# Strided attention and a gated feed-forward on eight cores: the first two tiles taken together, the first queries computed ahead, more projection matmuls at a head's start, and row loads on GpSimd's queue

## The chip, the cores and the metric

One Trainium2 chip, 8 cores. Each core works on one batch element with the same program and exchanges nothing with the others. The metric is the device time of the slowest core in microseconds (us); lower is better.

## The reference

```python
xn = layernorm(x)                                    # x: [8, 4096, 1024], f32
# attention: 16 heads of 64; query i sees key j if j % 4 == 0 or |i - j| <= 8
q, k, v = xn @ q_w, xn @ k_w, xn @ v_w
a = softmax(where(allowed, (q * sigmoid(us)) @ k.T / 8, -inf)) @ v
attn = a @ o_w + o_b
# feed-forward with a one-row shift
xp = shift_down_by_one(xn)
xr, xk = mu_r*xn + (1-mu_r)*xp, mu_k*xn + (1-mu_k)*xp
ffn = sigmoid(xr @ W_r.T) * (square(relu(xk @ W_k.T)) @ W_v.T)
return x + attn + ffn
```

## The kernel before

A core's 4096 rows are cut into 8 tiles `t` of 512 rows, each of 4 blocks `f` of 128 rows (block 0 holds the rows whose number is a multiple of 4, so its keys are the strided ones). The work has two stages.

**Projection stage.** For each tile: VectorE (DVE) takes the statistics of a block and normalizes it (lines 469 to 483), TensorE transposes it (755 to 762), DVE copies it into `xnT` (485 to 500). TensorE then runs groups of 8 matmuls of 512 columns, each group into one of PSUM banks 2 to 7 in turn (`group`, 764; a group waits until the bank of six groups earlier is evacuated, 180): 8 groups of keys, 8 of values, 8 of the feed-forward's keys (weights `wfk`, input `xk`), then 16 alternating between `wfr` with `xr` and `wfv` with `kact`. DVE makes `xk` and `xr` (542 to 552), the squares `kact` of ScalarE's (ACT) rectified output (559 to 563), and the gated sum (573, 578). GpSimd (POOL) adds the bias to a second load of the rows (426) and stores the sum to `y_scr` (430). SyncE (SP) loads the rows, loads them again, and stores `xnT`, keys and values to scratch tensors, in one hand-written order (280 to 303). The five weight matrices are loaded and cast by POOL's queue at the start (411 to 418): `k_w` in two halves once the third block of rows is there, then `v_w`, `wk_t`, `wr_t`, `wv_t`. Before the feed-forward's last 16 groups of tile 0 TensorE waits for both `wr_t` and `wv_t` (806 to 809).

**Attention stage.** First TensorE computes the queries of tile 0 (8 groups, 927 to 929), evacuated by DVE (584). Then come 64 pairs `p` of heads, 8 for each tile. A pair has 9 score steps (`KINDS`, 20): each writes a double bank of PSUM (0 to 5 in turn), ACT exponentiates it (747, 749), and TensorE later weighs the values with it (`weigh`, 887, into bank 6). Two pairs are a period of 9 batches of two steps. A batch issues its two score steps (after `e_done` of the step before, 939), then items of `WORK` (27): a number is that many matmuls of the work beside, a tuple is a weighing. A head is weighed by 8 matmuls, starting at strided group 0 (items `(0, 0)`, `(0, 5)`, `(1, 0)` and `(-1, 5)`, in batches 2, 4, 6 and 0). It can start only after DVE has copied the head before it out of bank 6, in two copies (598, 601).

The work beside is that of projections and outputs, called fills: a fill is one group of 8 matmuls into bank 7, the next tile's queries (847) or the output projection of the tile before (850). `pair_fills` (212) gives each pair two fills, a period four. Fill `n` waits until fill `n-1` is evacuated (835). DVE takes a query fill by a scaling (584) and an output fill by adding the rows loaded from `y_scr` (590), and POOL stores a block once both its halves are added (456 to 461). The rows come from `load_rows` (349), on SP's queue, at places in SP's loop over the pairs (396 to 401): blocks 0 and 1 of the previous tile at pair 2, block 2 at pair 5, block 3 at pair 6, each after the store that used its buffer. The same queue carries the sums and inverses (357 to 381), bands of keys and values, queries swapped between partition halves (330) and the next `xnT` (404).

Of the kernel before, what the change touches and what calls it, by code (L numbers as in the profile page):

```python
# [14 lines left out]
NT = S // 512  # L15
# [11 lines left out]
WORK = ((5, (-1, 5), (-1, 6), (-1, 7)), (3, (-1, "bo"), (-1, 8)), (5, (0, 0), (0, 2)), (3, (0, 3), (0, "be"), (0, 4)),  # L27
        (5, (0, 5), (0, 6)), (3, (0, 7), (0, "bo"), (0, 8)), (5, (1, 0)), ((1, 2), (1, 3), 1), (2, (1, "be"), (1, 4)))
# [16 lines left out]
def build_nc():  # L45
# [52 lines left out]
    xnT = B[:, 12416:16512]  # L98
    xk = B[:, 16512:20608]
# [15 lines left out]
    qw = [wfr[:, 6144 + i * 512: 6144 + (i + 1) * 512] for i in range(4)]  # L115
# [25 lines left out]

    c_ld, us_ld, ob_ld = sem("c_ld"), sem("us_ld"), sem("ob_ld")
# [34 lines left out]
    def group_bank(n):  # L177
        return 2 + n % 6

    def group_evacuated(n):  # L180

        t, j = divmod(n, 40)
        if j < 8:
            return k_evac, 8 * t + j + 1
        if j < 16:
            return v_evac, 4 * t + (j - 8) // 2 + 1
        if j < 24:
            return relu_done, 8 * t + j - 16 + 1
        if j % 2 == 0:
            return sig_done, 8 * t + (j - 24) // 2 + 1  # L190
        return gate_done, 8 * t + (j - 24) // 2 + 1

# [19 lines left out]
    def pair_fills(p):  # L212

        t, pr = divmod(p, 8)
        if t == 0:
            return [q_fill(1, 2 * pr), q_fill(1, 2 * pr + 1)] if pr < 4 else []
        if t == NT - 1:
            return [o_fill(t - 1, j) for j in ((), (), (), (), (0, 1), (2, 3), (4, 5), ())[pr]]
        first = q_fill(t + 1, 2 * pr) if pr < 4 else o_fill(t - 1, 2 * pr - 8)
        return [first, first + 1]  # L220

    def fill_bank(n):
        return 6 + n % 2 if n < 8 else (n % 6 if n >= NFILL - 10 else 7)
# [24 lines left out]
    def x_buffer(n):  # L248

        return x2[0] if n == 3 else xin[n if n < 3 else (n - 4) % 3]  # L250

    def x_loaded(n):
        return (x2_ld[0], 16) if n == 3 else (x_ld[n if n < 3 else (n - 4) % 3], 16)

    def x_count(n):

        return 16 if n <= 3 else 16 * ((n - 4) // 3 + 2)

    def sync_program(sp):
        sp.dma_start(out=ident[:], in_=ident_h).then_inc(c_ld, 16)  # L260
        for n in range(4):
            sp.dma_start(out=x_buffer(n), in_=x[n * 128:(n + 1) * 128, :]).then_inc(*x_loaded(n))
        sp.dma_start(out=mu_sb[:], in_=mu).then_inc(c_ld, 16)
        sp.dma_start(out=tiny[:, 0:1], in_=us).then_inc(us_ld, 16)
        sp.dma_start(out=obrep[:], in_=o_b).then_inc(ob_ld, 16)
        def load_x(n):
            if 4 <= n < 7:
                sp.wait_ge(xn_done, n - 3)
            elif n >= 7:
                sp.wait_ge(xn_done, n - 2)  # L270
# [9 lines left out]
        for t in range(NT):  # L280
            if t + 1 < NT:
                for n in range(4 * t + 4, 4 * t + 7):
                    load_x(n)
            sp.wait_ge(xT_evac, 4 * (t + 1))
            sp.dma_start(out=xnT_scr[t], in_=xnT[:]).then_inc(xT_st, 16)
            if t + 1 < NT:
                load_x(4 * t + 7)
            load_again(4 * t)
            load_again(4 * t + 1)
            sp.wait_ge(k_evac, 8 * (t + 1))  # L290
            sp.dma_start(out=ktc_scr[:, :, t * 384:(t + 1) * 384],
                         in_=ktcst[:].rearrange("p (i w) -> p i w", i=8)).then_inc(k_st, 16)
# [4 lines left out]
                         ).then_inc(kw_ld, 16)  # L297
            for f in range(1, 4):
                sp.wait_ge(v_evac, 4 * t + f + 1)
                sp.dma_start(out=v_rows[t, f - 1], in_=vst[f - 1]).then_inc(v_st[f - 1], 16)  # L300
            if t + 1 < NT:
# [21 lines left out]
        load_again(4 * NT - 2)  # L323
# [4 lines left out]
        load_again(4 * NT - 1)  # L328

        def swap_queries(p):  # L330
# [3 lines left out]
            if p >= 4:  # L334
# [8 lines left out]
        sp.dma_start(out=xnq[:], in_=xnT_scr[1]).then_inc(xq_ld, 16)  # L343
        sp.wait_ge(y_done, 8 * NT)
# [3 lines left out]

        def load_rows(t, f):
            if t == NT - 1 and f >= 2:  # L350
                sp.wait_ge(fill_ps, q_fill(NT - 1, 7) + 1)
            elif 2 * t + f // 2 >= 1:
                sp.wait_ge(o_st[f % 2], 16 * (2 * t + f // 2))
            r = 4 * t + f
            sp.dma_start(out=y_buffer(t, f), in_=y_scr[r * 128:(r + 1) * 128, :]).then_inc(y_loaded(t, f)[0], 16)
# [27 lines left out]
        for p in range(NPAIR):  # L383
# [12 lines left out]
            if t >= 1:  # L396
                if pr == 2:
                    load_rows(t - 1, 0)
                    load_rows(t - 1, 1)
                elif pr in (5, 6):  # L400
                    load_rows(t - 1, pr - 3)
            if pr == 4 and t + 2 < NT:
                sp.wait_ge(fill_ps, q_fill(t + 1, 7) + 1)
                sp.dma_start(out=xnq[:], in_=xnT_scr[t + 2]).then_inc(xq_ld, 16)
        load_rows(NT - 1, 2)
        load_rows(NT - 1, 3)
        load_rows(NT - 1, 0)
        load_rows(NT - 1, 1)

    def gpsimd_program(gp):  # L410
        gp.wait_ge(x_ld[2], 16)
# [4 lines left out]
        for i, (dst, src) in enumerate(((wv, v_w), (wfk, wk_t), (wfr, wr_t), (wfv, wv_t))):  # L416
            gp.dma_start(out=dst.rearrange("p (i m) -> p i m", i=8),
                         in_=src.rearrange("(i p) m -> p i m", p=128)).then_inc(w_ld[i], 16)
        gp.memset(vs[:].rearrange("p (k w) -> p k w", w=65)[:, :, 64:65], 1.0)
        gp.memset(B[:, 31872:34992].rearrange("p (k w) -> p k w", w=65)[:, :, 64:65], 1.0)  # L420
        gp.memset(onesf[:], 1.0).then_inc(ones_set, 1)
# [10 lines left out]
        for t in range(NT):  # L432
            if t == NT - 1:
# [5 lines left out]
                for i in range(3):  # L439
# [15 lines left out]
                     in_=o_w.rearrange("(i p) m -> p i m", p=128)).then_inc(wo_ld, 16)  # L455
        for t in range(NT):
            for j in range(1, 8, 2):
# [3 lines left out]
                gp.dma_start(out=out[r * 128:(r + 1) * 128, :], in_=y_buffer(t, f)).then_inc(y_stored(t, f)[0], 16)  # L461
        for f in range(4):
            gp.wait_ge(*y_stored(NT - 1, f))

    def vector_program(v):
# [19 lines left out]
        def take_transposed(n):  # L485
            t, c = divmod(n, 4)
            v.wait_ge(xT_ps, n + 1)
            if c == 0 and t >= 1:
# [10 lines left out]
            v.tensor_copy(xnT.rearrange("p (i w) -> p i w", i=8)[:, :, c * 128:(c + 1) * 128],  # L499
# [13 lines left out]
        take_transposed(3)  # L513
        v.wait_ge(us_exp, 1)
# [5 lines left out]
        v.wait_ge(c_ld, 32)  # L520
        v.tensor_scalar(mum1[:], mu_sb[:], -1.0, None, ALU.add).then_inc(mu_done, 1)
        v.wait_ge(mu_done, 1)
        for t in range(NT):
            more = t + 1 < NT
            n1 = 4 * (t + 1)
            if more:
                statistics(n1)
                statistics(n1 + 1)
                statistics(n1 + 2)
            v.wait_ge(xT_evac, 4 * (t + 1))  # L530
            if t >= 1:
                v.wait_ge(fv_ps, 8 * t)
            d3 = diff.rearrange("p (i w) -> p i w", i=8)
            x3 = xnT.rearrange("p (i w) -> p i w", i=8)
            f3 = xf3[t % 2].rearrange("p (i w) -> p i w", i=8)
# [3 lines left out]
            if more:  # L539
                normalize(n1)  # L540
            v.wait_ge(diff_done, 2 * (t + 1))
            for i in range(8):
                c = slice(i * 512, (i + 1) * 512)
                v.scalar_tensor_tensor(xk[:, c], diff[:, c], mum1[:, 8 + i:9 + i], xnT[:, c],
                                       ALU.mult, ALU.add).then_inc(xk_done, 1)
            if more:
                normalize(n1 + 1)
                statistics(n1 + 3)
            for i in range(8):
                c = slice(i * 512, (i + 1) * 512)  # L550
                v.scalar_tensor_tensor(xr[:, c], diff[:, c], mum1[:, i:i + 1], xnT[:, c],
                                       ALU.mult, ALU.add).then_inc(xr_done, 1)
            if more:
                normalize(n1 + 2)
                normalize(n1 + 3)
                take_transposed(n1)
                take_transposed(n1 + 1)
            v.wait_ge(xr_done, 8 * (t + 1))
            for m in range(8):
# [474 lines left out]
```

## Time and profile before

| | us |
|---|---|
| median of 3 runs | 1395.38 (1393.19 to 1397.66) |
| the profiled execution, its own time | 1392.55 |
| its span, slowest core (7) | 1391.0 |
| its span, fastest core (4) | 1370.1 |
| TensorE matmul busy | 1264.8 (91%) |
| VectorE, ScalarE, GpSimd busy | 691.5, 753.0, 123.3 |

The profile is of core 7. In the timeline views a row gives start, length, engine, line, operation, output and input tiles, count, and in brackets the idle time before it with what ended it; W and B are the two large tensors in which most buffers lie.

### The profile page before, as it was taken

The numbers are of one execution on the slowest core, as the hardware profiler recorded it, in microseconds if no ns is written. First come the engines' busy times: TensorE is split into PE (matmuls) and PEld (weight loads), VectorE is DVE, ScalarE is ACT, GpSimd is POOL, SyncE is SP. The second block draws the span as 40 slices with busy tenths as digits, with TensorE's granted clock in tenths as the row PEclk, the third lists the DMA queues.
The fourth block names the chain that finished last, engine by engine and source line by source line (L and its number), as shares of the span: only waits on it lengthen the run. The fifth ranks groups of instructions, "written<-read, shape, count | busy, mean of one in ns | idle before, by whom it ended". The sixth has DMA issues, their size and how long they took to land.

```text
span 1391.0 us, 21345 instructions; the slowest of 8 cores (1370.1 to 1391.0 us)
## 1 busy us (share of the span) xinstructions
PE 1264.8 (91%) x6920; PEld 527.6 (38%) x6920; DVE 691.5 (50%) x1045; ACT 753.0 (54%) x948; POOL 123.3 (9%) x113
## 2 busy tenths in 40 slices
PE   2669999999999999997979999899798999998886
PEld 1334444444444444442323333333333333333332
DVE  5515747474747383433445355444353554545452
ACT  1223333332424242413887868677677677888870
POOL 2101111111111111030000000000000000000000
PEclk9889999999999999999999999999999999999997
DMA  9984242424343342746224414524435144251252
GB/s 212 194 144 167 96 167 96 167 96 163 99 145 117 115 146 103 186 137 137 63 77 109 135 55 127 150 59 124 134 91 152 56 127 151 65 159 65 74 171 92
DMA packets 86041, 171.13 MB, mean 123 GB/s; under 512 B 15808, under 2 KB 42432, under 8 KB 83888
## 3 DMA queue, kind: packets, MB, share of 16 engines
q1 hardware_dynamic: 68400, 121.53, 30.0%
q0 software_dynamic: 17536, 48.24, 13.1%
q8 instruction: 61, 1.00, 0.3%
q14 instruction: 44, 0.36, 0.1%
HBM read 119.85 MB, written 55.13 MB: 126 GB/s over the span
## 4 chain that ended last, share of the span: by engine, by line
PE 81%; DMA 10%; issue 3%; DVE 2%; ACT 1%; SPq 1%; another core or an unknown queue 1%; POOL 1%; DVEq 0%; POOLq 0%; ACTq 0%
PE ps L769 38%; PE ps L898 16%; PE ps L847 8%; PE ps L850 7%; PE ps L883 4%; DMA B<-y_scr 4%; PE ps L880 4%; DMA W<-v_w 3%; PE ps L910 2%; DMA B<-x 1%; ACT W L749 1%; PE ps L873 1%; DVE obrep L601 1%; PE ps L760 1%
## 5 line engine op out<-in xcount | busy, mean ns | idle before, releaser
L749 ACT ACTIVATE W<-ps 128x1024 bf16<-128x1024 f32 x512 | 492.6, 1023 | 129.6 <-PE ps L884 80.3
L769 PE MATMUL ps<-W,B 128*128 128x512 bf16 x1536 | 339.2, 382 | 22.5 <-DMA W<-wv_t 11.3
L898 PE MATMUL ps<-W,vs 128*65 128x512 bf16 x1024 | 282.8, 383 | 32.2 <-DVE obrep L601 13.5
L769 PE MATMUL ps<-B,W 128*128 128x512 bf16 x1024 | 228.8, 382 | 8.7 <-DMA W<-k_w 8.7
L769 PEld LDWEIGHTS ps<-W,B 128*128 128x128 bf16 x1536 | 150.5, 98 | 205.8 <-issue 30.6
L850 PE MATMUL ps<-W 128*128 128x512 bf16 x512 | 135.1, 388 | 19.6 <-DVE B L590 19.0
L898 PEld LDWEIGHTS ps<-W,vs 128*65 128x65 bf16 x1024 | 94.0, 111 | 149.7 <-issue 103.8
L769 PEld LDWEIGHTS ps<-B,W 128*128 128x128 bf16 x1024 | 100.3, 99 | 128.4 <-issue 12.8
L847 PE MATMUL ps<-B,W 128*128 128x512 bf16 x512 | 133.6, 384 | 8.1 <-DMA B<-xnT_scr 5.3
L590 DVE TENSOR_TENSOR B<-ps,B 128x512 f32<-128x512 f32 x64 | 44.3, 692 | 167.1 <-PE ps L850 131.4
L727 ACT ACTIVATE B<-ps 128x512 f32<-128x512 f32 x64 | 38.2, 597 | 152.4 <-PE ps L769 144.0
L573 DVE TENSOR_TENSOR B<-B,ps 128x512 f32<-128x512 f32 x64 | 44.0, 687 | 119.1 <-PE ps L769 87.8
L426 POOL TENSOR_TENSOR B<-B,obrep 128x1024 f32<-128x1024 f32 x32 | 78.6, 2464 | 217.6 <-DMA B<-x 211.4
L601 DVE COPY obrep<-ps 1x512 f32<-1x512 f32 x128 | 87.9, 686 | 4.0
L881 PE MATMUL ps<-W,ktw 64*128 64x512 bf16 x256 | 87.8, 383 | 0.0
L598 DVE COPY B<-ps 64x512 f32<-64x512 f32 x88 | 60.1, 683 | 49.6 <-PE ps L898 48.9
L883 PE MATMUL ps<-W,ktw 64*128 64x512 bf16 x256 | 82.8, 384 | 0.3
L747 ACT ACTIVATE W<-ps 108x1024 bf16<-108x1024 f32 x64 | 65.3, 1021 | 30.8 <-PE ps L873 29.6
L461 POOL DMA_DIRECT2D out<-B x32 | 17.0, 533 | 723.8 <-DVE B L590 723.8
L720 ACT ACTIVATE B<-ps 128x512 bf16<-128x512 f32 x64 | 38.2, 597 | 75.2 <-PE ps L769 75.2
L850 PEld LDWEIGHTS ps<-W 128*128 128x128 bf16 x512 | 41.7, 99 | 97.2 <-issue 62.9
L847 PEld LDWEIGHTS ps<-B,W 128*128 128x128 bf16 x512 | 41.0, 98 | 83.9 <-issue 49.3
(75 smaller groups left out, 1058.7 us busy)
## 6 DMA issues: line engine op xcount, KB each, us to landing
B<-x SPq DMA_DIRECT2D x64, 512.0 KB, 5.4
y_scr<-B POOLq DMA_DIRECT2D x32, 512.0 KB, 3.4
B<-y_scr SPq DMA_DIRECT2D x32, 512.0 KB, 8.1
out<-B POOLq DMA_DIRECT2D x32, 512.0 KB, 2.9
B<-rec_scr SPq DMA_DIRECT2D x30, 512.0 KB, 6.9
xnT_scr<-B SPq DMA_DIRECT2D x8, 1024.0 KB, 9.8
B<-xnT_scr SPq DMA_DIRECT2D x8, 1024.0 KB, 10.0
B<-v_scr SPq DMA_DIRECT2D x30, 219.4 KB
```

Of the source, the lines that this page charges most:

```text
L426: gp.tensor_tensor(x2[r % 2], x2[r % 2], obrep[:], ALU.add).then_inc(ob_added, 1)
L598: v.tensor_copy(ua[p % 6][half, :], bank(6)[0:64, :]).then_inc(av_evac, 1)
L601: v.tensor_copy(den[p % 2][64 * h:64 * h + 1, :], bank(6)[64:65, :]).then_inc(den_evac, 1)
L747: a.activation(bp[p % 2][0:108, :], src[0:108, :], AF.Exp).then_inc(e_done, 1)
L749: a.activation(pbuf[place(p, k)], src, AF.Exp).then_inc(e_done, 1)
L769: inst = pe.matmul(bank(group_bank(n)), weights(i), moving(i), start=(i == 0), stop=(i == 7))
L847: inst = pe.matmul(bank(b), wq[:, i * 1024 + j * 128: i * 1024 + (j + 1) * 128], xnq[:, i * 512:(i + 1) * 512], start=(i == 0), stop=(i == 7))
L850: inst = pe.matmul(bank(b), attnT[t % 2][:, i * 512 + f * 128: i * 512 + (f + 1) * 128], wo[:, i * 1024 + half * 512: i * 1024 + (half + 1 ...
L880: pe.matmul(bank(b), keys[lower, 0:128], q[lower, :], start=True, stop=True)
L881: inst = pe.matmul(bank(b + 1), keys_w[upper, :], qw[p % 4][upper, :], start=True, stop=True)
L883: pe.matmul(bank(b), keys_w[lower, :], qw[p % 4][lower, :], start=True, stop=True)
L898: inst = pe.matmul(bank(6)[0:65, :], vs[:, w:w + 65], moving, start=(g + i == 0), stop=(g + i == 7))
```

## The change

- **First two tiles together.** The order of groups is now: keys of tile 0 (transposes of blocks 4 to 7 between its last four groups), keys of tile 1, values of tiles 0 and 1, then the feed-forward of tile 0 and that of tile 1; tiles 2 to 7 as before. Tile 1's transposed rows lie in `xnT1` (the later half of `vs`), its differences in `diff1` (in `kts`), its keys to be stored in the place of `xr`; rows 4 to 7 are loaded at once into the place of `wfv`. There is one `xk`, one `xr` and one `kact` still: `xr` of tile 1 is written when the last group of tile 0's feed-forward is done (`fv_ps`). POOL starts the weights when the sixth block of rows is there (third before), and `wv_t` also waits for the first eight blocks to be normalized.
- **Queries of tile 0 ahead.** Their 8 groups stand in the last tile, between the feed-forward's keys and its last 16 groups, in banks 2 to 7 in turn.
- **Work beside.** Matmuls of the fills by batch: 7, 1, 7, 1, 7, 1, 7, 0, 1 with four fills, where they were 5, 3, 5, 3, 5, 3, 5, 1, 2. Tile 0's periods have 3, 3, 2, 0 fills (4, 4, 0, 0 before). Periods with two fills spread them as 4, 0, 4, 0, 4, 0, 4.
- **Rows from GpSimd's queue.** `load_rows` is issued by POOL: after the store of a block, POOL waits for that store to land and loads the next block of that buffer.

```diff
-WORK = ((5, (-1, 5), (-1, 6), (-1, 7)), (3, (-1, "bo"), (-1, 8)), (5, (0, 0), (0, 2)), (3, (0, 3), (0, "be"), (0, 4)),
-        (5, (0, 5), (0, 6)), (3, (0, 7), (0, "bo"), (0, 8)), (5, (1, 0)), ((1, 2), (1, 3), 1), (2, (1, "be"), (1, 4)))
+WORK = (((-1, 5), (-1, 6), (-1, 7)), ((-1, "bo"), (-1, 8)), ((0, 0), (0, 2)), ((0, 3), (0, "be"), (0, 4)),
+        ((0, 5), (0, 6)), ((0, 7), (0, "bo"), (0, 8)), ((1, 0),), ((1, 2), (1, 3)), ((1, "be"), (1, 4)))
+BESIDE = {4: ((7, 1, 7, 1, 7, 1, 7, 0, 1), (0, 1, 2, 3)), 3: ((7, 1, 7, 1, 7, 1, 0, 0, 0), (0, 1, 2)),
+          2: ((4, 0, 4, 0, 4, 0, 4, 0, 0), (1, 3)), 0: ((0,) * 9, ())}
...
+    xnT1 = vs[:, 4160:8256]
+    diff1 = kts.rearrange("p (i w) -> p i w", i=8)[:, :, 512:1024]
...
         if t == 0:
-            return [q_fill(1, 2 * pr), q_fill(1, 2 * pr + 1)] if pr < 4 else []
+            return [q_fill(1, m) for m in ((0, 1), (2,), (3, 4), (5,), (6,), (7,), (), ())[pr]]
...
+        store_transposed(0)
+        store_transposed(1)
+        store_keys(0)
+        sp.dma_start(out=obrep[:], in_=o_b).then_inc(ob_ld, 16)
+        store_keys(1)
+        store_values(0)
+        load_again(0)
+        load_again(1)
+        store_values(1)
+        for n in range(8, 11):
+            load_x(n)
...
     def gpsimd_program(gp):
-        gp.wait_ge(x_ld[2], 16)
+        gp.wait_ge(*x_loaded(5))
...
+            if i == 3:
...
+                gp.wait_ge(xn_done, 8)
...
+        for i in range(2):
+            gp.wait_ge(y_st[i], 16 * 2 * NT)
+        load_rows(0, 0)
+        load_rows(0, 1)
         for t in range(NT):
+            if t == NT - 2:
+                load_rows(NT - 1, 2)
+                load_rows(NT - 1, 3)
             for j in range(1, 8, 2):
                 gp.wait_ge(fill_evac, o_fill(t, j) + 1)
...
                 gp.dma_start(out=out[r * 128:(r + 1) * 128, :], in_=y_buffer(t, f)).then_inc(y_stored(t, f)[0], 16)
+                if t < NT - 1:
+                    load_rows(t + f // 2, (f + 2) % 4)
...
+        differences(0)
+        mix_keys(0)
+        differences(1)
+        mix_receptance(0)
+        v.wait_ge(xr_done, 8)
+        for m in range(8):
+            square(0, m)
+        gate(0, 0)
+        mix_keys(1)
+        for f in range(1, 4):
+            gate(0, f)
+        statistics(8)
+        statistics(9)
+        statistics(10)
+        normalize(8)
+        normalize(9)
+        mix_receptance(1)
+        statistics(11)
+        v.wait_ge(xr_done, 16)
+        for m in range(8):
+            square(1, m)
...
+            if not more:
+                pe.wait_ge(wq_ld, 16)
+                pe.wait_ge(xq_ld, 16)
+                for m in range(8):
+                    group(t, 40 + m, lambda i: wq[:, i * 1024 + m * 128: i * 1024 + (m + 1) * 128],
+                          lambda i: xnq[:, i * 512:(i + 1) * 512]).then_inc(fill_ps, 1)
...
-        pe.wait_ge(wq_ld, 16)
+        pe.wait_ge(kw_ld, 16 * NT)
+        scores(0)
         pe.wait_ge(sig_done, 8 * NT - 1)
         pe.wait_ge(gate_done, 8 * NT - 1)
-        for n in range(8):
-            for _ in fill(n):
-                pass
...
+        scores(1)
```

## Rows read from the trace of the kernel before

**Rows 1.** Windows: busy time and count of each engine, granted clock, DMA share, GB/s.
```profile
800.00:900.00 100.00, 93.21 (x548) 34.89 (x549) 50.81 (x77) 72.94 (x76) 2.66 (x5) 0.98 0.41 114
```
**Rows 2.** Timeline of TensorE, core 7, 0 to 170 us.
```profile
28.49 16.88 PE L769 MATMUL ps<-B,W 128*128 128x512 bf16 x64 [8.70 <-DMA W<-k_w]
...
99.94 29.11 PE L769 MATMUL ps<-W,B 128*128 128x512 bf16 x128 [11.27 <-DMA W<-wv_t]
128.89 13.98 PE L769 MATMUL ps<-B,W 128*128 128x512 bf16 x64
```
**Rows 3.** Queues, 0 to 110 us (share of 16 engines), and an issue's landing time.
```profile
q0 software_dynamic: 6240, 10.49, 65.0%
q1 hardware_dynamic: 4160, 8.57, 26.5%
...
W<-wv_t POOLq DMA_DIRECT2D x1, 2048.0 KB, 83.9
```
**Rows 4.** Timeline of DVE, core 7, end of tile 0's feed-forward.
```profile
131.62 0.69 DVE L578 TENSOR_TENSOR B<-B 128x512 f32<-128x512 f32 x1 [0.54 <-DVE B L573]
```
**Rows 5.** Groups of instructions by line and shape: count, busy, mean ns, idle before.
```profile
L551 DVE SCALAR_TENSOR_TENSOR B<-B,mum 128x512 bf16<-128x512 bf16 x64 | 65.3, 1087 | 0.0
...
L544 DVE SCALAR_TENSOR_TENSOR B<-B,mum 128x512 bf16<-128x512 bf16 x64 | 43.1, 745 | 0.1
...
L472 DVE BATCH_NORM_STATS2 lnsml<-B 128x6 f32<-128x512 f32 x32 | 21.8, 680 | 11.5 <-DMA B<-x 11.1 <-DVE mum L521 0.2
```
**Rows 6.** Timeline of TensorE, core 7, from the last projections into the attention stage.
```profile
595.45 27.89 PE L769 MATMUL ps<-W,B 128*128 128x512 bf16 x128
623.18 3.62 PE L847 MATMUL ps<-B,W 128*128 128x512 bf16 x16
...
648.31 0.62 PE L880 MATMUL ps<-B,kts 64*128 64x512 bf16 x1
...
687.84 0.37 PE L880 MATMUL ps<-B,kts 64*128 64x512 bf16 x1 [0.16 <-issue]
...
707.26 0.37 PE L880 MATMUL ps<-B,kts 64*128 64x512 bf16 x1 [0.66 <-ACT W L749]
```
**Rows 7.** Timeline of DVE, core 7: the last gate.
```profile
626.94 0.68 DVE L573 TENSOR_TENSOR B<-B,ps 128x512 f32<-128x512 f32 x1
```
**Rows 8.** Waits of TensorE, 640 to 1360 us: total, times, longest.
```profile
PE ps L850 <- DVE B L590: 19.0, 5, 6.8
PE ps L898 <- DVE obrep L601: 13.5, 16, 1.8
```
**Rows 9.** Timeline of TensorE, core 7, the longest of those waits.
```profile
986.60 2.29 PE L850 MATMUL ps<-W 128*128 128x512 bf16 x5 [6.79 <-DVE B L590]
```
**Rows 10.** Timeline of SP, core 7: rows loaded for block 2.
```profile
788.79 0.39 SPq L355 DMA_DIRECT2D B<-y_scr  x1
```
**Rows 11.** Timeline of DVE, core 7: the addition that waits for them.
```profile
799.78 0.69 DVE L590 TENSOR_TENSOR B<-ps,B 128x512 f32<-128x512 f32 x1 [6.75 <-DMA B<-y_scr]
```
**Rows 12.** Timeline of POOL, core 7: the store of block 0, same tile.
```profile
780.68 0.54 POOL L461 DMA_DIRECT2D out<-B  x1 [139.06 <-DVE B L590]
```
**Rows 13.** DMA issues of the page: count, KB each, median us to landing.
```profile
B<-y_scr SPq DMA_DIRECT2D x32, 512.0 KB, 8.1
out<-B POOLq DMA_DIRECT2D x32, 512.0 KB, 2.9
```
**Rows 14.** Timeline of TensorE, core 7, one period with four fills.
```profile
840.11 0.37 PE L880 MATMUL ps<-B,kts 64*128 64x512 bf16 x1 [0.16 <-issue]
...
847.06 1.02 PE L898 MATMUL ps<-W,vs 128*65 128x512 bf16 x4 [0.17 <-issue]
...
858.06 0.39 PE L883 MATMUL ps<-W,ktw 64*128 64x512 bf16 x1
...
861.76 0.37 PE L880 MATMUL ps<-B,kts 64*128 64x512 bf16 x1 [0.16 <-issue]
```
**Rows 15.** Timeline of TensorE, core 5: the last weights.
```profile
103.79 30.48 PE L769 MATMUL ps<-W,B 128*128 128x512 bf16 x128 [11.85 <-DMA W<-wv_t]
```

More of the change, by code:

```diff
@@ new lines, in gate @@
+        def gate(t, f):
+            r = 4 * t + f
+            for half in range(2):
+                n = 8 * t + 2 * f + half
+                xh = x2[r % 2][:, half * 512:(half + 1) * 512]
+                v.wait_ge(sig_done, n + 1)
+                v.wait_ge(fv_ps, n + 1)
+                v.tensor_mul(sig[n % 2], sig[n % 2],
+                             bank(group_bank(t, 24 + 2 * (2 * f + half) + 1))).then_inc(gate_done, 1)
+                v.wait_ge(gate_done, n + 1)
+                v.wait_ge(ob_added, r + 1)
+                v.tensor_tensor(xh, xh, sig[n % 2], ALU.add).then_inc(y_done, 1)
@@ L762, in transposes, with group @@
             inst.then_inc(xT_ps, 1)
-        def group(n, weights, moving):
+        def group(t, j, weights, moving):
+            n = slot(t, j)
             if n >= 6:
@@ new lines, in values, with feed_keys @@
+        def values(t, f):
+            for half in range(2):
+                inst = group(t, 8 + 2 * f + half,
+                             lambda i: rows_T(t)[:, i * 512 + f * 128: i * 512 + (f + 1) * 128],
+                             lambda i: wv[:, i * 1024 + half * 512: i * 1024 + (half + 1) * 512])
+            inst.then_inc(v_ps, 1)
+        def feed_keys(t, m):
+            group(t, 16 + m, lambda i: wfk[:, i * 1024 + m * 128: i * 1024 + (m + 1) * 128],
+                  lambda i: xk[:, i * 512:(i + 1) * 512]).then_inc(fk_ps, 1)
@@ new lines, in feed_values @@
+        def feed_values(t, f):
+            for half in range(2):
+                w = slice(half * 512, (half + 1) * 512)
+                j = 24 + 2 * (2 * f + half)
+                group(t, j, lambda i: xr[:, i * 512 + f * 128: i * 512 + (f + 1) * 128],
+                      lambda i: wfr[:, i * 1024:(i + 1) * 1024][:, w]).then_inc(r_ps, 1)
+                if f == 0 and half == 0:
+                    pe.wait_ge(kact_done, 8 * (t + 1))
+                group(t, j + 1, lambda i: kact[:, i * 512 + f * 128: i * 512 + (f + 1) * 128],
+                      lambda i: wfv[:, i * 1024:(i + 1) * 1024][:, w]).then_inc(fv_ps, 1)
@@ L774, in tensor_program @@
+        pe.wait_ge(c_ld, 16)
         for n in range(4):
             transposes(n)
-        for t in range(NT):
+        pe.wait_ge(xT_evac, 4)
+        for m in range(8):
+            if m % 4 == 0:
+                pe.wait_ge(wk_ld[m // 4], 16)
+            keys(0, m)
+            if m >= 4:
+                transposes(m)
+        pe.wait_ge(xT_evac, 8)
+        for m in range(8):
+            keys(1, m)
+        pe.wait_ge(w_ld[0], 16)
+        for t in range(2):
+            for f in range(4):
+                values(t, f)
@@ new lines, in tensor_program @@
+        pe.wait_ge(w_ld[1], 16)
+        for t in range(2):
+            pe.wait_ge(xk_done, 8 * (t + 1))
+            for m in range(8):
+                feed_keys(t, m)
+            if t == 0:
+                pe.wait_ge(w_ld[2], 16)
+                pe.wait_ge(w_ld[3], 16)
+            pe.wait_ge(xr_done, 8 * (t + 1))
+            if t == 1:
+                transposes(8)
+                transposes(9)
+            for f in range(4):
+                feed_values(t, f)
+                if t == 1 and f == 1:
+                    transposes(10)
+                    transposes(11)
@@ L777, in tensor_program @@
+        for t in range(2, NT):
             more = t + 1 < NT
```

420 lines of the change are left out of this document (237 added, 183 removed).

## The prediction

> **What bounds the kernel now.** I read the windows first, then TensorE's timeline, then who it waits for. In the projection stage TensorE runs matmuls back to back; in the attention stage it is busy 93% of a stretch where ScalarE is busy 73% [rows 1]. So the time goes down only where TensorE stands or runs at the lower of its two clocks (1.2 against 2.4 GHz), and four places show that.
>
> First the start. Keys of tile 0 begin at 28.5 us; the feed-forward's last groups begin at 99.94, after 11.3 us of waiting for `wv_t` [rows 2]. Until then the DMA engines are full: of the first 110 us the weights' queue takes 65%, SP's 26.5% for 8.57 MB, which is 3.4 us for 1 MB [rows 3]. Tile 0's last sum then ends 3.4 us behind TensorE [rows 2, 4], and of DVE's work there a mixing of `xr` costs 0.74 to 1.09 us and a half block's statistics 0.68 [rows 5].
>
> Second the change of stages. The projections end at 623.2, the second batch of scores starts at 648.31 [rows 6]. Between them stand 64 query matmuls (13.9 us) and 11.2 us that are waits and slow matmuls. The last gate starts at 626.94 [rows 7], 4.4 us behind TensorE with its length.
>
> Third the rows of `y_scr`. TensorE waits 19.0 us in five places for the addition that evacuates a fill [rows 8], and the longest is followed by five matmuls in 2.29 us where about 1.2 is usual, the lower clock [rows 9]. The cause: block 2's rows are issued at 788.79, late in SP's order [rows 10], the addition waits 6.75 us for them [rows 11], though the buffer's store was issued at 780.68 [rows 12] and a store lands in 2.9 [rows 13].
>
> Fourth the head starts: a period lasts 21.65 us, and each has gaps where a head's weighing begins, as at 847.06 [rows 14].
>
> **The change, part by part.** All on core 7, span 1391.0.
>
> *Two tiles together.* Keys and values of tile 1 are 128 matmuls. At 27.73/128 = 0.217 us [rows 6] that is 27.7 us of work now done before `wv_t` is needed. TensorE would get there at 28.5 + 5 x 64 x 0.217 = 97.9, plus 3.0 for the lower clock at the start (64 matmuls took 16.9, not 13.9 [rows 2]), about 1.8 for four transposes and 1.7 for the copies of tile 1's last block: 104.4. But `wv_t` comes later. POOL's start of the weights, moved behind the sixth block, I cost at nothing: the loads of rows 4 to 7 fill the engines in its place. If that cover fails it costs up to 4 us. Ahead of `wv_t` SP now puts a second `xnT` (1.05 MB), keys (0.92) and values (0.80): 2.77 MB x 3.4 = 9.4 us. The rows of tile 2, queued without a wait behind tile 1's values at about 91 us, are 1.57 MB more, 5.3 us [rows 3]. So `wv_t` lands between 99.9 + 9.4 = 109.3 and 114.6; I take 113, nearer the upper end since SP reaches those loads some 20 us before. What remained from there to the end of the projections was 523.2 us [rows 2, 6]; it loses 27.7 and gains 13.9 for the queries put into it: 509.4.
>
> A new wait is added. `xr` of tile 1 may be written only when tile 0's feed-forward is done, and TensorE has just 64 matmuls (13.9 us) to hide it. On DVE's queue ahead of it stand: the last sum (3.4 us late), three blocks of statistics (six halves and their aggregates, 4.6), two normalizations (1.6), then eight mixings of 0.74 to 1.09, 5.4 to 8.7 with the overlap of each and the next taken out. `xr` is ready 15.0 to 18.3 us after tile 0, so TensorE stands 1.1 to 4.4. Behind it are one more block's statistics (1.6) and eight squares, which ScalarE's rectifying waits for two at a time, some 6 us; the first group that reads them would be due at 16.5 and starts at 23 to 26. Total wait 6.5 to 9.5; I take 9 with some slow matmuls after it. The bounds are 0 (if DVE catches up) and 15. The end of the projections is 113.3 + 509.4 + 9 = 631.7, 8.5 later than before.
>
> *Queries ahead.* The 11.2 us of waits between the stages shrink to the 4.5 by which the last gate is late, which nothing hides: second batch at 636.2 instead of 648.3. The queries' weights and rows have landed when the feed-forward's keys end, by up to 2 us; a late landing would cost that. **Gain 12.1** for the two parts; DVE's evacuations of the queries (0.75 each to a group's 1.73) stay hidden.
>
> *Rows from POOL's queue.* SP loses 32 issues; POOL, idle in this stage, gets them, and its next store waits behind the landing of the last one, 2.9 us where stores are 11 us apart. Block 2's load is issued at 780.7 + 0.5 + 2.9 = 784.1, 4.7 us earlier, also ahead of the inverses and the next `xnT` that SP issues meanwhile. With 8.1 us in the middle of the landings [rows 13] it lands at 792.2; the addition was ready at 793.0 [rows 11]. So the stall goes, with 0.8 us to spare. The 19.0 us of waiting and about 0.8 us of slow matmuls after each [rows 8, 9] are 23; I leave 1 for late landings: **gain 22**, bounds 8 and 23.
>
> That POOL's issue itself costs nothing more is read from its stores: 0.54 us each, with DVE copying all the time [rows 12]. The Trainium skill (SBUF — State Buffer, in "SBUF: two separate sides") says that a DMA issued from GpSimd waits for its descriptors while VectorE runs a two-port operation, some 3.1 us where 0.62 is usual. By that rule each of the 32 loads would come 2.5 us later and some of the stall would stay; the rows of the stores don't agree with it here.
>
> *Seven matmuls at a head's start.* In the period of rows 14 the starts in batches 2, 4 and 6 stand 0.34, 0.27 and 0.28 us after the last fill matmul, 0.9 in sum, while DVE makes its two copies; 2 x 0.217 = 0.43 more work covers each. But the matmuls come out of other batches. Batches 7 and 8 last 3.70 us (858.06 to 861.76) [rows 14] because ScalarE's four steps of 0.92 and its latencies fill them; they keep that length with two fill matmuls fewer, which lengthens the others by 0.43. Batch 1, with one fill matmul, falls to ScalarE's pace and gives back 0.2. **Gain 0.27 a period**, 25 periods of four fills: 6.8. Bounds 0 and 0.9 a period. The single bank 7 has to be emptied between a fill's eighth matmul and the next batch's first; that leaves 1.4 us for a DVE operation of 0.7.
>
> *Tile 0's and tile 7's fills.* A period without fills lasts 19.4 us (687.84 to 707.26), with latencies that cover two fills for nothing [rows 6]. Sixteen matmuls move there from tile 0's first two periods and eight are spread better in the last: about **2**, bounds 0 and 5.
>
> **Sum.** 1391.0 - 12.1 - 22 - 6.8 - 2 = 1348.1 on core 7. Core 7 had its weights early and its rows late; on core 5 `wv_t` came 3.9 us later [rows 15], and the slowest core will be of that kind: 1352.0. The profiled execution's own time was 1.5 above its span, and the median of the runs 2.8 above that: **1356**.
>
> **Rivals.**
> 1. *The serial `xr` and the loads eat the start.* The extra bytes cost 3.4 us/MB and the wait of tile 1 reaches its 15: the end of the projections is 8 us later, 1364. For it: DVE's queue at that point has no slack. Against: undisturbed mixings take 0.74.
> 2. *POOL's rows stay late.* The margin is 0.8 us, and POOL's loads share the engines with the same inverses and bands. If 12 to 14 of the 22 us remain: 1369. It decides once a load lands 0.8 us later than I have it. The Trainium skill's rule above (SBUF — State Buffer) belongs here; an estimate by its figures is 2.5 us later for each load, so waits of 1.7 us where block 2 is added and slow matmuls after them, some 12 us in all, 1368.
> 3. *Everything is covered.* `wv_t` lands as TensorE arrives (104.4, -8) and all 0.9 us a period is gained (-16): 1332; one of the two: 1340 to 1348.
> 4. *Slower.* One mechanism: bank 7. Before, the next fill began at least 1.1 us after the last one's end plus a long batch; now a fill ends one matmul into an odd batch, and an odd batch is short. If DVE, held by copies and scalings, empties the bank x us late, each of some 106 fills adds x. It decides from x = 0.38 (40 us in all), and at 0.5 the time is 1409. DVE is half idle in this stage [rows 1], which speaks against it.
> 5. *The change doesn't do what it says:* the fills are hidden either way, and only the rows count: 1395 - 22 = 1373.
>
> **How the numbers follow.** Forecast 0.50, rival 1 0.15, rival 2 0.12, rival 3 0.13, rival 4 0.04, rival 5 0.06. The range 1338 to 1373 takes in the forecast's own bounds (the head starts by 7 and 16, the landing by 4 and 8, the wait of tile 1 by 6 and 9, the rows by 14, not all on one side) and rivals 1 and 2; left out are 4, the far end of 3 and part of 5. A measurement of this kernel tells 0.3% (4.2 us) from no change. Faster by more: 0.95; within: 0.02; slower: 0.03.
>
> **What the profile after would show.** Right: no TensorE wait for `v_w`; a wait for `wv_t` of 5 to 10 us that ends near 113; in tile 1 two or three waits of 6 to 10 us in sum, released by lines that write `xr` and `kact`; second batch of scores near 636; waits of output fills for DVE under 3 us in sum; periods of 21.4; queries of tile 0 inside the last tile. Wrong: `wv_t` at 104 or less; loads of `y_scr` that still end a wait; periods over 21.6 or under 20.9; any sizeable wait for bank 7.

## The result, and the profile after

The changed kernel takes 1360.39 us at the median (1359.35 at the lowest), the kernel before took 1396.52 beside it: a ratio of 0.9747, 95% interval 0.972 to 0.9773, so 2.5% faster. Disturbed runs, one of each kernel here (without them the medians are 1359.85 and 1395.38) and one or two of four in experiments 2, 5, 8 and 10, are left out of every ratio, and where they lift a median the other runs are told. The profiled execution's own time is 1360.94 us, its slowest core (5) spans 1359.4, its fastest (0) 1350.5. The time lies 4.4 us above the forecast, but the steps that make it up did not all hold.

TensorE's timeline of the changed kernel, core 5, answers to [rows 2, 15]:

```profile
32.31 10.22 PE L943 MATMUL ps<-B,W 128*128 128x512 bf16 x40 [12.93 <-DMA W<-k_w]
...
106.77 15.72 PE L943 MATMUL ps<-B,W 128*128 128x512 bf16 x64 [13.74 <-ACT B L854]
122.32 27.79 PE L943 MATMUL ps<-W,B 128*128 128x512 bf16 x128
```

The waits for `v_w` and `wv_t` are gone: the last 128 matmuls start without one. Instead TensorE stands 13.7 us one step earlier, at the feed-forward's keys (106.77), and what it waits for is a bank that ScalarE has not emptied; after it the 64 matmuls take 15.7 us, not 13.9, at a granted clock of 0.89. Why ScalarE is late is in the chain of waits of core 5 and in its own timeline:

```profile
67.14 18.14 SPq L333
...
85.38 20.13 DMA v_scr<-B
...
105.60 1.03 ACT B L854
```

```profile
105.60 3.09 ACT L854 ACTIVATE B<-ps 128x1024 bf16<-128x1024 f32 x3 [21.80 <-DMA v_scr<-B]
```

SyncE takes 18.1 us to issue one small copy (line 333, the second copy of the keys, 128 KB). Only then does it issue the store of tile 0's values, which lands 20.1 us later. Tile 1's values go through the same buffers `vst`, so ScalarE waits 21.8 us for that store before it evacuates them, and their banks stay full. The queues of the first 110 us, answering to [rows 3], and the landing of the last weights:

```profile
q0 software_dynamic: 6240, 10.49, 66.3%
q1 hardware_dynamic: 6231, 11.22, 33.9%
...
W<-wv_t POOLq DMA_DIRECT2D x1, 2048.0 KB, 55.7
```

The two shares make 100%: SP moves 11.22 MB there, where it moved 8.57 before. `wv_t`, issued at 47.9, lands at 103.6. On core 7 it lands at 103.2, and SP's queue has moved only this much there by then:

```profile
q1 hardware_dynamic: 5480, 9.38, 30.7%
```

The waits of TensorE on core 5 from 100 to 180 us show tile 1:

```profile
PE ps L943 <- ACT B L854: 13.7, 1, 13.7
PE ps L943 <- DVE B L652: 4.7, 1, 4.7
PE ps L943 <- ACT B L863: 1.9, 1, 1.9
PE ps L933 <- DVE B L646: 0.7, 1, 0.7
```

The last three are tile 1's, 7.3 us in sum: from the last row up the mixing of `xr`, ScalarE's rectifying behind it, the squares. On core 7 the projections end here (answers to [rows 6]):

```profile
611.89 27.79 PE L943 MATMUL ps<-W,B 128*128 128x512 bf16 x128
639.61 0.39 PE L1090 MATMUL ps<-B,kts 64*128 64x512 bf16 x1
...
642.43 3.14 PE L1057 MATMUL ps<-B,W 128*128 128x512 bf16 x7 [2.21 <-DVE B L661]
...
645.82 0.38 PE L1090 MATMUL ps<-B,kts 64*128 64x512 bf16 x1
```

The second batch of scores comes at 645.82, where it came at 648.31. In the attention stage, the waits of TensorE on core 7 from 640 to 1360 us (answer to [rows 8]), then the page's issues (answer to [rows 13]) and POOL's timeline on core 5 (answer to [rows 10, 12]):

```profile
PE ps L1108 <- DVE obrep L752: 13.1, 13, 1.8
...
PE ps L1060 <- DVE B L677: 0.4, 1, 0.4
```

```profile
B<-y_scr POOLq DMA_DIRECT2D x32, 512.0 KB, 4.4
out<-B POOLq DMA_DIRECT2D x32, 512.0 KB, 3.3
```

```profile
776.61 0.54 POOL L538 DMA_DIRECT2D out<-B  x1 [126.05 <-DVE B L677]
780.17 0.53 POOL L524 DMA_DIRECT2D B<-y_scr  x1 [3.02 <-DMA out<-B]
```

The 19.0 us of waits for the additions are 0.4. A load of rows is issued 3.6 us after the store that frees its buffer, and lands 4.4 us later at the median, where it took 8.1 on SP's queue. Last a period, on core 5: the matmuls of line 1083 open the band step of a pair (answers to [rows 14]):

```profile
852.10 0.40 PE L1083 MATMUL ps<-B 64*128 64x128 bf16 x8
...
864.99 0.40 PE L1083 MATMUL ps<-B 64*128 64x128 bf16 x8
...
873.24 0.37 PE L1090 MATMUL ps<-B,kts 64*128 64x512 bf16 x1 [0.46 <-DVE B L677]
...
873.45 0.40 PE L1083 MATMUL ps<-B 64*128 64x128 bf16 x8
```

12.89 + 8.46 = 21.35 us, where it was 21.65. At each of 25 period starts TensorE now stands some 0.45 us, 11.3 us in all on core 7, and the view puts this down to the evacuation of a fill, as at 873.24. It is not bank 7: the step behind the wait writes banks 0 to 5 and waits for queries of a tile before, their swapped copy and `e_done`, of which ScalarE's `e_done` is the likely one. Batches 7 and 8 last 3.71 us (869.53 to 873.24), as forecast (3.70).

### The profile page after: what moved, and what is told of

Read it like the earlier page. It is cut to its first block, busy times and chain, and to the rows that moved or that the text cites. A ratio compares the mean times of both kernels' runs of the same rounds, so it can differ in the third digit from the quotient of the medians.

```text
span 1359.4 us, 21363 instructions; the slowest of 8 cores (1350.5 to 1359.4 us)
## 1 busy us (share of the span) xinstructions
PE 1251.8 (92%) x6920; PEld 537.0 (40%) x6920; DVE 694.2 (51%) x1045; ACT 750.0 (55%) x948; POOL 140.5 (10%) x146
## 4 chain that ended last, share of the span: by engine, by line
PE 83%; DMA 5%; DVE 4%; issue 3%; SPq 2%; ACT 1%; POOL 1%; DVEq 0%; POOLq 0%; ACTq 0%
PE ps L943 36%; PE ps L1108 16%; PE ps L1060 9%; PE ps L1057 8%; PE ps L1093 5%; PE ps L1090 5%; PE ps L1120 2%; DMA v_scr<-B 1%; SPq L333 1%; PE ps L1083 1%; DMA W<-k_w 1%; ACT W L922 1%; DMA B<-x 1%; DMA y_scr<-B 1%; PE ps L933 1%
## 5 line engine op out<-in xcount | busy, mean ns | idle before, releaser
L943 PE MATMUL ps<-W,B 128*128 128x512 bf16 x1472 | 323.5, 381 | 6.6 <-DVE B L652 4.7
L943 PE MATMUL ps<-B,W 128*128 128x512 bf16 x1024 | 228.8, 383 | 26.7 <-ACT B L854 13.7
L943 PEld LDWEIGHTS ps<-W,B 128*128 128x128 bf16 x1472 | 144.0, 98 | 180.8 <-issue 11.7
L943 PEld LDWEIGHTS ps<-B,W 128*128 128x128 bf16 x1024 | 100.3, 99 | 147.1 <-issue 31.7
L1108 PEld LDWEIGHTS ps<-W,vs 128*65 128x65 bf16 x1024 | 102.2, 112 | 107.3 <-issue 45.8
L1057 PE MATMUL ps<-B,W 128*128 128x512 bf16 x448 | 116.1, 382 | 3.5 <-DVE B L661 3.5
L920 ACT ACTIVATE W<-ps 108x1024 bf16<-108x1024 f32 x64 | 65.3, 1021 | 35.5 <-PE ps L1083 35.5
L1060 PEld LDWEIGHTS ps<-W 128*128 128x128 bf16 x512 | 46.0, 99 | 83.8 <-issue 43.2
L646 DVE SCALAR_TENSOR_TENSOR B<-B,mum 128x512 bf16<-128x512 bf16 x56 | 55.2, 1054 | 41.7 <-DMA ktc_scr<-B 41.7
L652 DVE TENSOR_TENSOR B<-B 128x512 bf16<-128x512 bf16 x64 | 35.1, 555 | 74.6 <-ACT B L863 74.3
```

What stands on the lines that cost most here:

```text
L920: a.activation(bp[p % 2][0:108, :], src[0:108, :], AF.Exp).then_inc(e_done, 1)
L943: inst = pe.matmul(bank(group_bank(t, j)), weights(i), moving(i), start=(i == 0), stop=(i == 7))
L1057: inst = pe.matmul(bank(b), wq[:, i * 1024 + j * 128: i * 1024 + (j + 1) * 128], xnq[:, i * 512:(i + 1) * 512], start=(i == 0), stop=(i == 7))
L1060: inst = pe.matmul(bank(b), attnT[t % 2][:, i * 512 + f * 128: i * 512 + (f + 1) * 128], wo[:, i * 1024 + half * 512: i * 1024 + (half + 1 ...
L1108: inst = pe.matmul(bank(6)[0:65, :], vs[:, w:w + 65], moving, start=(g + i == 0), stop=(g + i == 7))
```

## The experiments

Experiments 1, 3, 4 and 6 ran on one chip (the kernel before took 1393.34 us there), 2, 5, 7 and 9 on a second (1395.63), 8 and 10 on a third (1396.42, the fastest run 1391.73). All ratios are to the kernel before on the same chip; between chips the ratios are compared, not the times.

**1. Rows back on SP's queue**, at the places where they stood before, all else as changed.

```diff
-            gp.dma_start(out=y_buffer(t, f), in_=y_scr[r * 128:(r + 1) * 128, :]).then_inc(y_loaded(t, f)[0], 16)
+            sp.dma_start(out=y_buffer(t, f), in_=y_scr[r * 128:(r + 1) * 128, :]).then_inc(y_loaded(t, f)[0], 16)
```

> The changed kernel with the rows of y_scr loaded by SP at their old places (two at pair 2, one at pair 5, one at pair 6) and nothing else undone. Theory: the waits of output fills for their rows come back at the tile boundaries, 10 to 25 us of TensorE waiting and slow matmuls on the slowest core, 1370 to 1385 us; addition lines wait for B<-y_scr again, with block 2's load issued about 8 us after the store of block 0. Rival: the rows were late only because fills and SP's other work stood differently, and with the new spacing they are in time from either queue: within 3 us of the changed kernel.

Measured: 1381.45 us, ratio 0.9906 (0.9869 to 0.9943), some 22 us over the changed kernel's 0.9747. On its slowest core (1), waits of TensorE from 640 to 1380 us:

```profile
PE ps L1060 <- DVE B L677: 15.1, 5, 4.4
```

The waits are back, so the rows are worth some 20 us here and the queue is their cause.

**2. The rows alone**: the kernel before with `load_rows` moved to POOL, nothing else.

> The kernel before with only the loads of y_scr moved to GpSimd's queue. My theory, that SP's order alone makes the rows late: the waits of output fills for DVE's additions (19.0 us in the kernel before) fall under 3, and the time falls by 17 to 24 us, to about 1373. The rival, that the engines or the rows' own store make them late: the waits stay over 10 us and the time falls by less than 8. A second rival: another wait appears in the place of the one removed, so that it falls by 8 to 15.

Measured: ratio 0.9912 (0.9891 to 0.9933), its runs 1381.16 and 1383.61: 12 us. The waits for additions are gone as the theory said, but the gain is not 17. No new wait took their place (so the second rival's reason fails too, though its number holds): the slowest core changed. Before, it was core 7, which began its second batch at 647.9 us (the first of its two steps; [rows 6] show the second) and stood 19.0 us for rows; with the rows moved it spans 1370.6. Now it is core 2, which begins that batch at 656.2 and had stood only 7.1 us for rows. An early core had lost its lead in the attention stage, and what it gets back the slowest core never lost.

**3. The old spacing** of the work beside.

```diff
-BESIDE = {4: ((7, 1, 7, 1, 7, 1, 7, 0, 1), (0, 1, 2, 3)),
+BESIDE = {4: ((5, 3, 5, 3, 5, 3, 5, 1, 2), (0, 1, 2, 3)),
```

> The changed kernel with the four-fill periods back at 5, 3, 5, 3, 5, 3, 5, 1, 2 matmuls a batch (in batch 7 the one matmul now stands ahead of the weighings). Theory: each of 25 periods is 21.65 again instead of 21.36, 7 us in all, 1367; the gaps at head starts in batches 2, 4 and 6 are back. Rival: the period is set by the sum of TensorE's work, and where the fills stand changes nothing: 21.36 to 21.4 and 1360.

Measured: 1367.93 us, ratio 0.9813 (0.9775 to 0.9851). On core 0 three band steps:

```profile
844.23 0.40 PE L1083 MATMUL ps<-B 64*128 64x128 bf16 x8
...
852.96 0.40 PE L1083 MATMUL ps<-B 64*128 64x128 bf16 x8
...
874.62 0.40 PE L1083 MATMUL ps<-B 64*128 64x128 bf16 x8
```

8.73 us where the changed kernel has 8.46; the period is 21.66 again (852.96 to 874.62). 0.30 a period, 7.5 us over 25 periods, is the spacing's part; the ratios give 9 us, with an interval of some 5 on either side.

**4. The pair taken apart**: tiles 0 and 1 one after another as before, with the three other parts of the change.

> The kernel before with the rows on GpSimd's queue, the new spacing of the fills and the first queries ahead, but tiles 0 and 1 one after the other as before. Theory: taking the two tiles together is worth little, since its wait ahead of tile 0's feed-forward (13.7), its waits in tile 1 (7.3) and slow matmuls after them nearly use up the 27.7 us of work moved: this kernel is 0 to 4 us slower than the changed one, 1360 to 1364, and its projections end within 2 us of the changed kernel's. Rival: the pair is worth what the prediction had for it, 5 us or more: 1365 to 1372.

Measured: 1358.53 us, ratio 0.9745 (0.9714 to 0.9776), the same as the changed kernel's 0.9747. Its slowest core (5) waits 11.4 us for `v_w` and 11.4 for `wv_t`, as before, and its projections end at 642.1, where the changed kernel's end at 640.4. In the changed kernel the pair is worth nothing.

**5. The queries back** behind the last tile's feed-forward.

> The changed kernel with the 64 query matmuls of tile 0 put back behind the last tile's feed-forward, as before. My theory: the projections end 13.9 us earlier, but the second batch of scores starts 5 to 8 us later than in the changed kernel (646), near 652, because the waits and slow matmuls between the stages return; the time is 5 to 8 us longer, about 1366. The rival, that the last gate and not the place of the queries sets that start: the second batch within 2 us of 646, and the time within 2 us of the changed kernel's 1360.

Measured: 1372.73 us, ratio 0.9839 (0.9823 to 0.9856): 12 to 13 us slower than the changed kernel, twice the theory's size. Its slowest core (0):

```profile
629.53 3.62 PE L1048 MATMUL ps<-B,W 128*128 128x512 bf16 x16
636.29 13.41 PE L1048 MATMUL ps<-B,W 128*128 128x512 bf16 x47 [3.15 <-DVE B L667]
...
656.52 3.00 PE L1048 MATMUL ps<-B,W 128*128 128x512 bf16 x7 [6.27 <-DMA B<-xnT_scr]
...
659.45 0.39 PE L1081 MATMUL ps<-B,kts 64*128 64x512 bf16 x1
```

From the end of the projections to the second batch pass 29.9 us, 13.9 of them queries: 16.0, where the changed kernel has 5.9 on core 7 and 2.9 on core 0. In the middle of the eight cores the second batch starts at 656.0, 9 us later than in the changed kernel (646.6). Beside the gate's wait (3.15) stands one of 6.3 us for the next `xnT`, which SP may load only when the queries have read the old one. With the queries ahead that load is ahead too. The rival is out.

**6. The copies of the keys behind the values.** Only the copies of line 333 for tiles 0 and 1 move, behind tile 1's values.

> The changed kernel with one thing moved in SP's order: the copies of keys into the other partition half (ktw) of tiles 0 and 1 stand behind tile 1's values and tile 2's row loads instead of behind each tile's keys. Theory: the 13.7 us that TensorE waits ahead of tile 0's feed-forward come from tile 0's value stores, which stand behind an issue of 18 us of the second ktw copy; with it moved they are issued at about 72 us instead of 85 and the wait shrinks to under 4 us. What is late next is xr of tile 0, held by the stored keys of tile 1 (41.7 us of waiting now), and wv_t at 104: total gain 3 to 9 us, 1352 to 1358. Rival: the engines are full, and the values land at 100 or later whenever they are issued: gain under 2 us.

Measured: 1357.74 us, ratio 0.9742 (0.9704 to 0.9781), no difference from the changed kernel that can be told. On core 6, the changed kernel first:

```profile
90.18 11.89 SPq L340 DMA_DIRECT2D v_scr<-B  x3
...
108.57 2.86 ACT L854 ACTIVATE B<-ps 128x1024 bf16<-128x1024 f32 x3 [20.44 <-DMA v_scr<-B]
```

```profile
78.76 9.62 SPq L344 DMA_DIRECT2D v_scr<-B  x3
...
106.22 1.03 ACT L860 ACTIVATE B<-ps 128x1024 bf16<-128x1024 f32 x1 [17.17 <-DMA v_scr<-B]
```

The stores of tile 0's values are issued 11.4 us earlier, but ScalarE sees the first of them landed only 2.4 us earlier, 27 us after its issue; over the eight cores the issue comes 5 to 15 us earlier, the landing between 2.6 us later and 8.0 earlier. The wait for a bank shrinks on every core, by 2.6 to 6.9 us (from 12.1 to 15.2 down to 8.1 to 10.4), and not to the theory's under 4. So the long issue of line 333 is a part of the cause, and its shorter wait is too little to be seen in the time. With the engines full, what stands ahead of those stores has to drain first, which the next experiment tests. The rival's landing near 100 or later (98.4 to 106.2) and its gain hold for the most part.

**7. Keys and values first**: what nobody needs soon goes behind.

```diff
-        store_transposed(0)
-        store_transposed(1)
         store_keys(0)
-        sp.dma_start(out=obrep[:], in_=o_b).then_inc(ob_ld, 16)
         store_keys(1)
         store_values(0)
+        sp.dma_start(out=obrep[:], in_=o_b).then_inc(ob_ld, 16)
...
             load_x(n)
+        store_transposed(0)
+        store_transposed(1)
+        swap_keys(0)
+        swap_keys(1)
```

(`swap_keys` is the copy that `store_keys` made for every tile.)

> The changed kernel with another order on SP's queue at the start: keys 0, keys 1, values 0, the receptance bias, values 1, rows 8 to 10, and only then the stores of both transposed tiles and the copies of the keys. My theory, that the copy of tile 1's values waits because some 3.9 MB (13 us at 3.4 us for 1 MB) stand ahead of the store of tile 0's values in full engines: that store lands 10 to 15 us earlier, the feed-forward's keys of tile 0 start at 93 to 97 instead of 106.8, their wait shrinks from 13.7 us to under 4, and the time falls by 6 to 12 us against the changed kernel, to about 1351, unless wv_t (landed at 103.6) then ends a wait of up to 4 us. The rival, that the weights' queue fills the engines whatever SP does: the start moves by less than 3 us, as in the experiment that moved only the copies of the keys, and the time by less than 3.

Measured: **1340.65 us**, ratio 0.9613 (0.9599 to 0.9628), 3.9% under the kernel before and, by the ratios, 19 us under the changed kernel. SP, ScalarE and TensorE on its slowest core (0), in that order, then TensorE's first keys on core 5:

```profile
71.91 7.23 SPq L344 DMA_DIRECT2D v_scr<-B  x3
```

```profile
91.06 1.03 ACT L860 ACTIVATE B<-ps 128x1024 bf16<-128x1024 f32 x1 [8.86 <-DMA v_scr<-B]
```

```profile
92.23 13.97 PE L949 MATMUL ps<-B,W 128*128 128x512 bf16 x63 [0.79 <-ACT B L860]
106.04 1.89 PE L949 MATMUL ps<-W,B 128*128 128x512 bf16 x8
...
158.38 15.10 PE L949 MATMUL ps<-W,B 128*128 128x512 bf16 x55 [4.92 <-DVE B L658]
```

```profile
30.18 10.42 PE L949 MATMUL ps<-B,W 128*128 128x512 bf16 x40 [10.74 <-DMA W<-k_w]
```

The stores are seen landed at 91.1. On core 0 the wait for a bank is 0.8 us where the changed kernel had 13.0, and the feed-forward's keys start at 92.2, not 104.2; on core 5 the wait of 13.7 is gone and they start at 91.1, not 106.8. They run at a granted clock of 1.00, in 14.0 us and not 15.7. `wv_t` ends no wait. Core 5 is 22.4 us shorter (1337.0): its projections end at 624.66 and not 640.38, 15.7 of them; 2.1 us lie in the change of stages (3.65, not 5.75) and 4.0 in the tail (below). The theory's cause holds; its size (6 to 12) was too small because it left out the slow matmuls behind the wait, the stages' change, the tail and one thing more: the first store of `xnT`, which the changed kernel issues at 20.9 us, no longer stands beside `k_w` (SP has moved 4.24 MB in the first 30 us of core 5, not 5.25). The first keys start at 30.2 on core 5, not 32.3, and at 28.9 in the middle of the eight cores, not 32.5. No run takes these 2 to 4 us apart from the values' stores. The engines are as full as before: 65.3% and 33.3% on core 5. Not the amount but the order was wrong.

**8. The new order without the pair.**

> Tiles 0 and 1 one after another, as in the experiment without the pair, with the later order on SP's queue for tile 0: keys and values first, then the transposed rows, the rows that are loaded again, the bias and the copy of the keys. My theory, that a single tile offers TensorE too little work ahead of wv_t: v_w lands up to 5 us earlier, but wv_t still ends its wait between 98 and 103 us, since the weights' 10.5 MB stand ahead of it either way; the time falls by less than 5 us against the kernel without the pair, to about 1355. The rival, that SP's order alone brings the 20 us and the pair nothing: the time falls to 1340 to 1345.

Measured: 1357.04 and 1358.30 us beside 1396.42 for the kernel before, so some 0.972 (two runs, no interval), where the kernel without the pair had 1358.53 and 0.9745. On core 2, TensorE:

```profile
82.65 1.01 PE L801 MATMUL ps<-identt,B 128*128 128x128 bf16 x8 [9.40 <-DVE B L539]
...
103.39 6.79 PE L810 MATMUL ps<-W,B 128*128 128x512 bf16 x22 [9.06 <-DMA W<-wv_t]
```

`wv_t` still ends its wait at 103.4. So neither the pair nor the order brings more than some 3 us alone, which the noise covers, and both together bring 18 us: the pair is the work that fills the time until `wv_t`, and the order lets TensorE do it.

**9. Its own place for `xr` of tile 1**, with the new order: `xr` of tile 1 is written over tile 0's transposed rows (tile 2's then lie where tile 1's lay), so DVE mixes it between gates of tile 0. The statistics and normalizations of tile 2, which stood ahead of tile 1's squares, are spread among them.

```diff
+        gate(0, 1)
+        gate(0, 2)
+        mix_receptance(1)
+        gate(0, 3)
...
-        mix_receptance(1)
```

> The same order on SP's queue, and xr of tile 1 written into the free transposed rows of tile 0, so that DVE mixes it during tile 0's feed-forward instead of after it. My theory, that the 7.3 us of waits of tile 1 come from the mixing behind tile 0's last read of xr: they shrink to under 3 us, and the time is 4 to 7 us under the kernel with the new order alone, about 1345. The rival, that DVE's queue as a whole is late there: the waits go to tile 0's own gates or to the squares of tile 1 and the time stays within 2 us of that kernel.

Measured: 1339.87 us, ratio 0.9603 (0.9582 to 0.9625), within 1 us of experiment 7. The waits for the mixing and the rectifying go, the one for the squares stays at 5.4 us (core 5). The rival holds: the time stays. That DVE's queue as a whole is late there, since statistics, normalizations and squares stand in one row, fits the wait that is left; it was not tested by itself.

**10. The last tile's rows on SP's queue.** This one is about the tail. From the last store's issue to the end of the span pass 9.1 to 9.2 us on every core of the kernel before and of experiment 1 (core 4, 1369.28 to 1378.4), and 11.3 to 11.5 in the changed kernel (core 6, 1342.69 to 1354.1).

> The kernel with keys and values first, with the four loads of y_scr for the last tile issued on SP's queue, so that GpSimd's queue carries only stores in the last tile. In the traces so far 9.1 us pass from the last store's issue to the end of the span where GpSimd issues no load of y_scr, and 11.4 where it issues all. First theory, that a load between the last stores costs this: it falls to 9.1 and the time by about 2 us, to 1338 or 1339. Rival, that it comes from the whole number of loads on that queue or from how they are counted: 11.4 stays, and the time is within 1 us of 1340.6. A wait for rows at the last tile's output fills would add up to 3 us.

Measured: 1340.36, 1343.88 and 1347.57 us, ratio 0.9624 (0.9575 to 0.9674); an interval of some 7 us on either side can't tell 2 us, so the trace decides. The last store on core 0, whose span is 1338.7:

```profile
1327.52 0.53 POOL L549 DMA_DIRECT2D out<-B  x1 [2.92 <-DMA out<-B]
```

11.2 us remain (1338.7 - 1327.5), so a load between the last stores is not what costs the 2 us. That they go with the loads on GpSimd's queue is shown both ways: experiment 1 takes the loads away and has 9.1, experiment 2 adds nothing but the loads and has 11.5 (core 7, 1359.10 to 1370.6). By what mechanism stays open.

## Why the prediction came out right, and where it was wrong

The time (1356 against 1360.4) came near by luck. On core 7, which the sum was made for, 1348.1 was forecast and 1358.9 came, 10.8 us more. Behind it the sum added 8.2 us for the slowest core (3.9), the execution's time over its span (1.5) and the median (2.8); 1.5 came (0.5, 1.5 and -0.5). So 6.7 us of allowances that did not come stood in for most of the 10.8.

- **Start: the step that failed.** I followed `wv_t` through the full engines and had it land at 113, by 2.77 to 4.34 MB more of SP's bytes ahead of it. It landed at 103.2 on core 7, and nobody waited for it. The 3.4 us for 1 MB held, the bytes did not: SP had moved 9.38 MB by then, 0.81 more than the 8.57 of before, and `wv_t` came 3.3 us later. The other bytes stood behind, and what they held up was theirs: I did not follow the stores of tile 0's values, which stand in the same full queue, and which tile 1's values must wait for because both use `vst`. The last 128 matmuls of tile 0 start at 121.5 on core 7, not 113: 8.5 us late. The rule that I used for the weights (bytes ahead times 3.4 us/MB) was not applied to the other transfers of the stage. POOL's later start, put at nothing, cost nothing on core 7 (first keys at 27.8, not 28.5), but in the middle of the eight cores they start at 32.5, not 29.6. Rival 1 came near (its end of the projections 8 us later, at 639.7, is what core 7 shows, 639.6), for another reason than it gave.
- **Tile 1's new waits:** 7.1 us on core 7, 7.3 on core 5, in the predicted 6.5 to 9.5, ended by the lines named and by ScalarE's rectifying between them. Right.
- **Change of stages:** from the end of the projections to the second batch 6.2 us on core 7 (4.5 forecast). With the two steps above the batch comes at 645.8, not 636.2, so the gain of 12.1 for pair and queries is 2.5 on core 7. Experiments 4 and 5 divide it: the pair nothing, the queries 12 on the slowest core. I had counted the `xnT` wait of 5 to 6 us among "11.2 us of waits" without saying that the early queries are what removes it.
- **Rows:** on core 7 the waits went from 19.0 to 0.4 us (22 forecast with the slow matmuls). Right in mechanism and place. The load lands 4.4 us after its issue, not 8.1, so the margin is wider than the 0.8 us I had. By the Trainium skill's rule (SBUF — State Buffer, "SBUF: two separate sides") such a load would come later beside a two-port operation of VectorE, by 2.5 us in an estimate from its figures. Nothing of the kind shows here: the issue takes 0.53 us, also with DVE's addition just beside it (780.32). Whether that addition, which reads PSUM and SBUF, is such an operation no run here shows. Rival 2 is out.
- **Spacing:** 0.30 a period against 0.27; experiment 3 gives it back. Right. No wait for bank 7 beyond 0.4 us: rival 4 is out.
- **The attention stage as a whole:** on core 7, from the second batch to the last wait of a weighing (1354.7 before, 1318.0 after), 706.4 us became 672.2, 34.2 less where 30.8 was forecast.
- **The tail, not in the sum:** from that wait to the end, 36.3 us became 41.0 on core 7. 2.3 of it is the time after the last store (experiment 10), the rest TensorE's lower clock: the granted clock was 0.51 in the first 11 us of the tail, and 0.69 there before.
- **From core 7 to the slowest core:** I added 3.9 for core 5, whose second batch in fact came 8.5 us later than core 7's before (656.4 against 647.9), and it had shorter row waits. The slowest core changed, as experiment 2 shows; a gain of 22 on one core was 12 for the metric. Here the cores lie closer together (1350.5 to 1359.4, against 1370.1 to 1391.0), and core 7 is only 0.5 us under the slowest.

On core 7: 9.6 us too little for the start and the change of stages, 3.4 too much left in the attention stage, 4.7 for the tail: 1348.1 + 9.6 - 3.4 + 4.7 = 1359.0.

## What to carry to other kernels

When weights fill the DMA engines, follow every transfer that someone waits for through the same queue, the small stores of reused buffers too, and put those first that free a buffer; an order that was harmless with one tile can take back all that a second tile was to bring. Make the sum on the core with the late start as well as on the slowest one, since a stall that only early cores have is no gain for the metric. A load taken out of another engine's long list of duties (here the rows, put on the queue that issues the stores they depend on) comes in time. Here it also landed sooner, 4.4 us after its issue and not 8.1.

## What was not expected of the hardware

- An issue on SP's queue can take 18.1 us (line 333, 128 KB) while the engines are full; with it out of the way the stores behind it were issued 11.4 us earlier on core 6 and landed 2.4 us earlier (experiment 6).
- The end of the kernel costs some 2.2 us more when GpSimd's queue also carries the loads of rows: 9.1 to 9.2 us after the last store in the kernel before and in experiment 1, 11.2 to 11.5 in the kernels with them.
- The tail at two clocks. After a wait of 1.83 us ahead of the last weighing the output's first matmuls run at 1.2 GHz on some cores and at 2.4 on others of the same execution (granted clock 0.53 on core 5 from 1318 to 1329 us, 1.00 on core 6 from 1318 to 1327). Core 5 and core 6 of the changed kernel:

```profile
1324.07 3.62 PE L1060 MATMUL ps<-W 128*128 128x512 bf16 x8
...
1324.75 1.90 PE L1060 MATMUL ps<-W 128*128 128x512 bf16 x8
```

  The tail is 41.0 us on cores 5 and 7 and 35.3 to 39.7 on the others. What decides which core gets the lower clock stays open.
